# Attention in two passes of scores: row maxima first, then transposed scores with the maxima subtracted on TensorE

## The edit

Scores are computed twice. The first pass is as before in shape (queries on partitions) and in steps of 512 keys for both heads at once; VectorE only takes maxima of it. The negated maxima of a pair, as two bfloat16 parts, and the constant of the far side are turned into rows (`mrow`) on TensorE. The second pass, 20 steps behind, computes 128 keys by 512 queries for both heads, adds band and `mrow` rows in PSUM by further matmuls, and ScalarE's exponential writes P in the layout that the products with V read. Row sums come from a matmul with ones; their inverse is exp(-ln(sum)) on ScalarE. V is kept twice, with the constant of either side added. The band of P is computed a third time by `pe_window`. The absolute sums of the feed-forward weights move to the projections, their scaling to GpSimd, the DMA issues of the bands to the sync engine, and the load of Wo to the end of the projections. New lines, cut to the core (`pe_rel` as before, per 2 x 192 columns; `pe_mrow` turns `mcol` with 4 matmuls of 128 columns and ScalarE copies the result; `act_window` is an exponential of 384 columns; `pe_band` as the end of the old `pe_av`):

```diff
+    def kinds(self, g, u):
+        r = u - 4 * g
+        if r <= -2:
+            return ((1, 0, 512),)
+        if r >= 3:
+            return ((0, 0, 512),)
+        c = 128 * (r + 1)
+        return tuple(k for k in ((0, 0, c), (2, c, c + 128), (1, c + 128, 512)) if k[1] < k[2])
...
+        s = self.sem
+        for i in range(0, ABS_AT, 2):
             e.wait_ge(s["proj_ps"], i + 1)
             e.activation(self.proj_dst(i), self.bank(i % 8), AF.Copy,
                          scale=1.0 if i < 32 else 0.125).then_inc(s["proj_act"], 1)
+        for i in range(64):
+            e.wait_ge(s["a_in%d" % (i % 3)], 16 * (i // 3 + 1))
+            w = self.wst[:, i % 3 * 1024: i % 3 * 1024 + 1024]
+            e.activation(w, w, AF.Abs, accum_out=self.wsum[:, i:i + 1]).then_inc(s["w_abs"], 1)
+    def sp_abs(self, e):
+        s = self.sem
+        e.wait_ge(s["z_out"], 16 * 5)
+        e.wait_ge(s["wq_in"], 64)
+        for i in range(64):
+            if i >= 3:
+                e.wait_ge(s["w_abs"], i - 2)
+            self.load_w(e, i, s["a_in%d" % (i % 3)])
...
+            c = tt * D + hf * 512
+            for dst, rv in ((self.vh, self.rv64), (self.vl, self.rv0)):
+                v = e.tensor_add(dst[:, c:c + 512].rearrange("p (h d) -> p h d", d=64),
+                                 self.bank(i % 8).rearrange("p (h d) -> p h d", d=64),
+                                 bass.AP(rv, 0, [[64, 128], [0, 8], [1, 64]]))
+            v.then_inc(s["proj_dve"], 1)
...
+    def pe_first(self, e, T):
+        s = self.sem
+        pr, st = divmod(T, 16)
+        tl, c = divmod(st, 4)
+        t = (pr // 8) * 4 + tl
         w0, w1 = self.window(t)
...
+        base = 128 * t - 32
+        a, b = max(base + w0, 512 * c), min(base + w1, 512 * c + 512)
+        if st == 0:
+            e.wait_ge(s["c_skew%d" % (pr % 3)], 32 * (pr // 3 + 1))
+        last = [None, None]
+        for hp in range(2):
+            j = 2 * T + hp
             if j >= 3:
...
+                e.wait_ge(s["mx"], j - 2)
+            hs = slice(hp * 64, hp * 64 + 64)
+            p = (pr % 8) * S
+            last[hp] = e.matmul(self.rbank(j), self.qt[hs, p + t * 128: p + t * 128 + 128],
+                                self.kt[hs, p + c * 512: p + c * 512 + 512], start=True, stop=a >= b)
+        if a < b:
+            for hp in range(2):
+                cb = (hp * 4 + tl) * WIN + a - base
+                last[hp] = e.matmul(self.rbank(2 * T + hp)[:, a - 512 * c: b - 512 * c], self.ident[:, :],
+                                    self.cb[pr % 3][:, cb: cb + b - a], start=False, stop=True)
+        for hp in range(2):
+            last[hp].then_inc(s["r_ps"], 1)
...
+    def pe_second(self, e, pr, u):
+        s = self.sem
+        g, p = pr // 8, (pr % 8) * S
+        j = self.ej["S", pr, u]
+        q = self.q0(pr)
+        last = [None, None]
+        for hp in range(2):
+            if j + hp >= 3:
+                e.wait_ge(s["e_done"], j + hp - 2)
+            hs = slice(hp * 64, hp * 64 + 64)
+            e.matmul(self.ebank(j + hp), self.kt[hs, p + u * 128: p + u * 128 + 128],
+                     self.qt[hs, q:q + 512], start=True, stop=False)
+        for tl in range(4):
+            d = u - 4 * g - tl
+            if abs(d) > 1:
+                continue
+            r0, r1, w0, w1 = ((96, 128, 0, 32), (0, 128, 32, 160), (0, 32, 160, 192))[d + 1]
+            for hp in range(2):
+                cb = (hp * 4 + tl) * WIN
+                e.matmul(self.ebank(j + hp)[r0:r1, tl * 128:tl * 128 + 128],
+                         self.cb[pr % 3][:, cb + w0:cb + w1], self.ident[:, :], start=False, stop=False)
+        if u == 0:
+            e.wait_ge(s["e_done"], self.ej["M", pr, 0] + 1)
+        for kind, c0, c1 in self.kinds(g, u):
+            for hp in range(2):
+                r = slice(hp * 64, hp * 64 + 3)
+                o = pr % 2 * 512
+                last[hp] = e.matmul(self.ebank(j + hp)[:, c0:c1], self.sel[kind][r, :],
+                                    self.mrow[r, o + c0:o + c1], start=False, stop=(c1 == 512))
+        for hp in range(2):
+            last[hp].then_inc(s["e_ps"], 1)
...
+    def pe_window(self, e, pr, i):
+        s = self.sem
+        hp = i // 2
+        j = self.ej["W", pr, i]
+        hs, r = slice(hp * 64, hp * 64 + 64), slice(hp * 64, hp * 64 + 2)
+        e.wait_ge(s["e_done"], j - 2)
+        for k in range(2):
+            tl = i % 2 * 2 + k
+            t = (pr // 8) * 4 + tl
+            w0, w1 = self.window(t)
+            o = self.ebank(j)[:, k * WIN + w0:k * WIN + w1]
+            q, kb = self.q0(pr) + tl * 128, (pr % 8) * S + 128 * t - 32
+            cb, mr = (hp * 4 + tl) * WIN, pr % 2 * 512 + tl * 128
+            e.matmul(o, self.qt[hs, q:q + 128], self.kt[hs, kb + w0:kb + w1], start=True, stop=False)
+            e.matmul(o, self.ident[:, :], self.cb[pr % 3][:, cb + w0:cb + w1], start=False, stop=False)
+            m = e.matmul(o, self.mrow[r, mr:mr + 128], self.onesb[r, 0:w1 - w0], start=False, stop=True)
+        m.then_inc(s["e_ps"], 1)
...
+    def pe_av(self, e, pr, u):
+        s = self.sem
+        e.wait_ge(s["e_done"], self.ej["S", pr, u] + 2)
+        if u == 0 and pr:
+            e.wait_ge(s["nrm"], pr)
+            e.wait_ge(s["ln"], 2 * pr - 1)
+        vb, pb = u * D + (pr % 8) * 128, (16 * pr + u) % NPT * 1024
+        for kind, c0, c1 in self.kinds(pr // 8, u):
+            v = self.vl if kind else self.vh
+            for hp in range(2):
+                e.matmul(self.psc[hp * 64:hp * 64 + 64, c0:c1], v[:, vb + hp * 64:vb + hp * 64 + 64],
+                         self.pt[:, pb + hp * 512 + c0:pb + hp * 512 + c1], start=(u == 0 and c0 == 0), stop=False)
+            for hp in range(2 if kind == 2 else 0):
+                e.matmul(self.psc[hp * 64:hp * 64 + 64, c0:c1], self.dmix[:, :],
+                         self.pt[:, pb + hp * 512 + c0:pb + hp * 512 + c1], start=False, stop=False)
+        for hp in range(2):
+            m = e.matmul(self.psm[hp * 64:hp * 64 + 64, :], self.onesb[:, 0:64],
+                         self.pt[:, pb + hp * 512:pb + hp * 512 + 512], start=(u == 0), stop=(u == 15))
+        m.then_inc(s["avs"], 1)
...
+        for T in range(NSTEP + 1):
+            a, st = divmod(T, 16)
+            b, u = divmod(T - LAG, 16)
+            if 0 <= b < NPAIR:
+                self.pe_second(e, b, u)
+            if a < NPAIR:
+                self.pe_first(e, T)
+            if a + 1 < NPAIR and st < 4:
+                self.pe_rel(e, a + 1, st)
+            if 0 <= b < NPAIR and u < 4:
+                self.pe_window(e, b, u)
+            if 1 <= a <= NPAIR and st == 2:
+                self.pe_mrow(e, a - 1)
+            if T == WS_AT + 2:
+                j = self.ej["ws", 0, 0]
+                e.wait_ge(s["e_done"], j - 2)
+                e.wait_ge(s["w_sc"], 1)
+                e.matmul(self.ebank(j)[:, 0:2], self.onesf[:, :], self.sw[:, 6:8],
+                         start=True, stop=True).then_inc(s["e_ps"], 1)
+            if u == 0 and b >= 1:
+                self.pe_av(e, b - 1, 15)
+                self.pe_band(e, b - 1)
+            if 0 <= b < NPAIR and u >= 2:
+                if u == 2:
+                    self.pe_av(e, b, 0)
+                self.pe_av(e, b, u - 1)
...
+    def act_exp(self, e, pr, u, hp):
+        s = self.sem
+        j, n = self.ej["S", pr, u] + hp, 16 * pr + u
+        e.wait_ge(s["e_ps"], j + 1)
+        if n >= NPT:
+            e.wait_ge(s["avs"], n - NPT + 1)
+        o = n % NPT * 1024 + hp * 512
+        e.activation(self.pt[:, o:o + 512], self.ebank(j), AF.Exp).then_inc(s["e_done"], 1)
...
+    def act_ln(self, e, pr):
+        s = self.sem
+        e.wait_ge(s["avs"], 16 * pr + 16)
+        if pr:
+            e.wait_ge(s["nrm"], pr)
+        e.activation(self.rec[:, :], self.psm[:, :], AF.Ln).then_inc(s["ln"], 1)
+    def act_inv(self, e, pr):
+        s = self.sem
+        e.wait_ge(s["ln"], 2 * pr + 1)
+        e.activation(self.rec[:, :], self.rec[:, :], AF.Exp, scale=-1.0).then_inc(s["ln"], 1)
...
+        for T in range(NSTEP + 2):
+            a, st = divmod(T, 16)
+            b, u = divmod(T - LAG, 16)
+            if 0 <= b < NPAIR:
+                self.act_exp(e, b, u, 0)
+            if u == 1 and b >= 1:
+                self.act_ln(e, b - 1)
+            if 0 <= b < NPAIR:
+                self.act_exp(e, b, u, 1)
+            if u == 1 and b >= 1:
+                self.act_inv(e, b - 1)
+            if a + 1 < NPAIR and st < 4:
+                self.act_rel(e, a + 1, st)
+            if 0 <= b < NPAIR and u < 4:
+                self.act_window(e, b, u)
+            if 1 <= a <= NPAIR and st == 2:
+                self.act_mrow(e, a - 1)
+            if T == WS_AT + 2:
+                j = self.ej["ws", 0, 0]
+                e.wait_ge(s["e_ps"], j + 1)
+                e.activation(self.sw[:, 8:10], self.ebank(j)[:, 0:2], AF.Copy).then_inc(s["e_done"], 1)
...
+    def dve_max(self, e, T):
```

(251 more changed lines are left out.)

538 lines of the change are left out of this document (147 added, 391 removed).

## The program it belongs to

```python
# attention, per batch row: S = 2048, D = 1024, H = 16 heads of dk = 64
Q = (x @ Wq.T).reshape(B, S, H, dk)          # K and V in the same way
rel_idx = jnp.clip(pos[None, :] - pos[:, None], -32, 32) + 32
scores = jnp.einsum('bihd,bjhd->bhij', Q, K) * inv_sqrt_dk
scores = scores + jnp.einsum('bihd,ijd->bhij', Q, rel_k_emb[rel_idx]) * inv_sqrt_dk
attn = jax.nn.softmax(scores, axis=-1)
ctx = jnp.einsum('bhij,bjhd->bihd', attn, V) + jnp.einsum('bhij,ijd->bihd', attn, rel_v_emb[rel_idx])
x = layernorm(x + ctx.reshape(B, S, D) @ Wo.T + b_o)
# then a feed-forward part with 4096 hidden channels: activations quantised to 8 bits, weights
# to -1, 0, 1 by their mean absolute value, a convolution over 3 tokens and silu between them
x = layernorm(x + bit_linear(silu(depthwise_conv1d(bit_linear(x, w1))), w2))
```

## Where the time went without the edit

| what | us |
|---|---|
| time, median of 3 | 2695.94 |
| time of the profiled execution | 2696.93 |
| its span on the slowest core | 2695.4 |
| TensorE busy | 1681.5 (62%) |
| VectorE busy | 1542.3 (57%) |
| ScalarE busy | 1049.9 (39%) |
| GpSimd busy | 983.4 (36%) |

### One profiled run, no edit

How to read it: one execution, slowest core, us unless ns; L and a number is a source line. 1 busy time by engine, 2 the same in 40 slices (tenths; PEclk the granted TensorE clock), 3 DMA queues, 4 the chain that set the end, 5 groups by cost and what they waited for, 6 DMA issues and landing times.

```text
span 2695.4 us, 26331 instructions; the slowest of 8 cores (2681.7 to 2695.4 us)
## 1 busy us (share of the span) xinstructions
PE 1681.5 (62%) x6418; PEld 604.0 (22%) x6418; DVE 1542.3 (57%) x2631; ACT 1049.9 (39%) x2076; POOL 983.4 (36%) x1310
## 2 busy tenths in 40 slices
PE   5994666667654555455564456655536686886865
PEld 2440111212111111111111112112222233333322
DVE  1134555566655554445554456655857777878782
ACT  0105666665554544445454445540003222232210
POOL 2002222223577777688877884332200000000000
PEclk9995555556555555555555556567768898898978
DMA  9207999997888889877888787777440010211112
GB/s 157 41 0 155 203 215 212 219 222 146 156 169 143 156 150 157 155 136 163 149 166 153 134 166 145 145 125 201 139 128 0 9 32 24 88 38 55 55 53 96
DMA packets 691408, 340.64 MB, mean 126 GB/s; under 512 B 628153, under 2 KB 648634, under 8 KB 690746
## 3 DMA queue, kind: packets, MB, share of 16 engines
q1 hardware_dynamic: 657082, 280.22, 50.6%
q0 software_dynamic: 34176, 58.74, 12.2%
HBM read 143.31 MB, written 52.96 MB: 73 GB/s over the span
## 4 chain that ended last, share of the span: by engine, by line
PE 23%; POOL 22%; DVE 17%; issue 12%; SPq 11%; DMA 9%; ACT 5%; DVEq 0%; POOLq 0%; ACTq 0%
SPq L676 9%; POOL wst L632 8%; POOL w L634 6%; PE pss L834 6%; DMA f_d<-fbuf 4%; PE pss L851 4%; DVE mx L470 3%; PE pss L254 3%; ACT p L421 3%; PE pss L329 3%; POOL pw L571 2%; DVE acc L975 2%; POOL pw L573 2%; PE pss L262 2%; SPq L688 1%
## 5 line engine op out<-in xcount | busy, mean ns | idle before, releaser
L470 DVE TENSOR_REDUCE mx<-pss 128x1 f32<-128x96 f32 (+8 forms) x752 | 638.7, 879 | 628.4 <-PE pss L329 390.3
L329 PE MATMUL pss<-kt,qt 64*128 64x512 bf16 x1024 | 523.5, 579 | 650.5 <-ACT p L421 513.0
L421 ACT ACTIVATE p<-pss,nb 128x96 bf16<-128x96 f32 (+8 forms) x752 | 622.9, 836 | 568.0 <-DVE nb L487 379.6
L834 PE MATMUL pss<-xqt,w1q 128*128 128x512 bf16 x1024 | 262.0, 415 | 102.8 <-DVE h L953 102.8
L329 PEld LDWEIGHTS pss<-kt,qt 64*128 64x128 bf16 x1024 | 87.1, 106 | 910.1 <-issue 894.5
L901 ACT ACTIVATE h<-pss,cb,cw 128x512 f32<-128x512 f32 x128 | 98.8, 776 | 420.8 <-PE pss L834 348.0
L851 PE MATMUL pss<-w2s,xq 128*128 128x512 fp8e4 x768 | 217.4, 394 | 27.1 <-DVE y L1023 13.0
L632 POOL TENSOR_SCALAR wst<-wst 128x1024 f32<-128x1024 f32 x64 | 233.1, 3643 | 0.6 <-ACT wst L456 0.2
L350 PE MATMUL psc<-pt,v 128*64 128x512 bf16 x1024 | 224.6, 587 | 9.5 <-DMA pt<-p 9.1
L634 POOL TENSOR_SCALAR w<-wst 128x1024 bf16<-128x1024 f32 x64 | 177.8, 2778 | 9.9 <-POOL wst L632 9.9
L834 PEld LDWEIGHTS pss<-xqt,w1q 128*128 128x128 fp8e4 x1024 | 104.3, 104 | 251.9 <-issue 155.8
(11 more groups left out here) (139 smaller groups left out, 2167.2 us busy)
## 6 DMA issues: line engine op xcount, KB each, us to landing
wst<-w_in SPq DMA_DIRECT2D x128, 512.0 KB, 4.9
w2s<-w2q_d SPq DMA_DIRECT2D x32, 512.0 KB, 3.7
f_d<-fbuf POOLq DMA_DIRECT2D x64, 192.0 KB, 6.4
cbuf<-f_d POOLq DMA_DIRECT2D x64, 192.0 KB, 4.6
u_d<-pw POOLq DMA_DIRECT2D x64, 192.0 KB, 6.4
xr<-x_in SPq DMA_DIRECT2D x16, 512.0 KB, 4.0
x_d<-xr SPq DMA_DIRECT2D x16, 512.0 KB, 2.6
y<-x_d SPq DMA_DIRECT2D x16, 512.0 KB, 7.9
```

The lines of the kernel that those rows point to most:

```text
L329: m = e.matmul(o[:, bk * 512:bk * 512 + 512], self.qt[hs, p * S + t * 128: p * S + t * 128 + 128], self.kt[hs, p * S + c0: p * S + c0 + 51 ...
L421: a = e.activation(self.p[:, n % 3 * S + c0: n % 3 * S + c1], self.pss[j % 3][:, c0 % 1024: c0 % 1024 + c1 - c0], AF.Exp, bias=self.nb[:, ...
L470: r = e.reduce_max(mx[:, col:col + 1], self.pss[j % 3][:, c0 % 1024: c0 % 1024 + c1 - c0], axis=AX)
L834: m = e.matmul(self.f1bank(f), self.w1q[:, kc * DH + hc * 128: kc * DH + hc * 128 + 128], self.xqt[:, kc * S + b * 512: kc * S + b * 512 + ...
```

## On the chip

Run time went up by 6.6%.

The kernel after takes 2869.55 us (median of 4 runs, 2855.91 to 2885.84) against 2696.68 us before: a ratio of 1.0664, 95% interval 1.0566 to 1.0762. It is slower by 6.6%, and the forecast of 2,290 us is missed by 580 us. Times in this text are medians of all executions of a kernel; the ratios are of its fast executions alone, since in some executions one die is granted a lower clock than the other.

What follows compares the result with a forecast made beforehand. The prediction took ScalarE to bound attention at 28 us per pair, about 36 with handoffs, TensorE's clock rising. Sum: 225 until attention, 45 to fill, 32 x 36 = 1,150, 870 for the rest: 2,290 us, range 2,160 to 2,530.

Steps and rivals of the forecast that it cites:

- a clock near 0.8 to 0.9: Attention: TensorE, short of time at the low clock, would be busy nearly always and so granted 0.8 to 0.9.
- the 36 us per pair: Attention: ScalarE's pace of 28 us, brought to about 36 by handoffs through three PSUM banks; 32 pairs make 1,150 us.
- The strongest way to the other side: Attention: small contractions keep the half clock or row-half pairs do not overlap; 50 us or more per pair, 2,740; slower 0.07.
- two matmuls in the two row halves would not overlap: Attention: the rival's other branch, TensorE needing 50 us or more per pair, about 2,740 us; slower in all 0.07.
- 51 us per pair at the low clock and 26 at the full one: TensorE in attention: 16 steps of five overlapping matmul pairs at 0.44 us, 35 us, plus 16 for windows, bands, small matmuls.
- ScalarE at 28 us per pair as the limit: Attention: 32 exponentials of about 0.68 us, 22 us, plus some 6 for evictions, windows, logarithm and inverse.
- handoffs: Attention: passing work through three PSUM banks would bring ScalarE's 28 us per pair to about 36.
- TensorE's work would be the price: Attention: each step has five pairs of 512-column matmuls, before it was two; 51 us per pair at the low clock.
- The start: Before the first product with V: 225 us until attention, then 45 to fill with first maxima and relative scores.
- the end: After attention: 870 us for the rest, the earlier load of Wo saving some 15 us.

## Afterwards

### Why the prediction was wrong

**The cause.** The kernel after takes 53.7 us for a pair (two heads and 512 queries, 32 pairs in all) where the kernel before took 49.1. It is slower because TensorE paces attention in it and was left, for most of the stage, at the lower of its two clock levels (1.2 of 2.4 GHz) although it was busy all the time: 993 of 1,000 us from 300 to 1,300 us, at a mean clock of 0.55. Only the rows of one matmul had to change to see what that costs: with the matmuls that subtract the maxima contracting 64 rows instead of 3 (61 of them zero, no more columns) the same kernel took 2255.75 us at a clock of 0.97, 614 us less. By an estimate about a hundred of these (2 x 0.11 us x 512 steps) come from two changes of the array's split per step that went away with it (explained below); with 32 rows, where no change of split goes away, the gain was 419 us.

**The step that failed.** The prediction said that a TensorE that is short at the low clock "would be busy nearly always, so I expect a clock near 0.8 to 0.9". It was busy nearly always, and the clock stayed near one half. With it went the 36 us per pair that the sum was made of: at 53.7 us the 32 pairs cost 566 us more, nearly all of the 580 us by which the forecast was missed. That expectation was read off two stretches of 128-row matmuls, the projections (1.00) and the feed-forward part (0.84), and carried over to 64-row and 3-row ones. The Trainium skill's page "TensorE: Matmul & The Clock Gate" tells the same story in its section "What's actually happening": a block sets the clock by how busy TensorE has been recently, and activity releases the throttle. This case's trace does not bear that out if busy means the profile's busy time; the measurement decides.

**What the runs showed in its place.** The clock moved with the rows that the matmuls contract, and rows that hold only zeros were enough. With 3, 32, 33 and 64 rows in the matmuls for the maxima it was 0.55, 0.83, 0.88 and 0.97 from 300 to 1,300 us, and the kernel took 2869.55, 2450.84, 2315.08 and 2255.75 us. With those matmuls left at 3 rows but both score passes over 128 rows (each head then gets the sum of two) the clock was 1.00 and the time 2465.07 us, even though the scores of the two heads then ran one after the other. So it is not the 3-row matmuls alone. With the row sums' matmuls, which contract 128 rows, left out for 14 of 16 key blocks the clock fell to 0.50, which fits. The steps from 3 to 32 rows and from 33 to 64 change nothing but the rows; whether the clock follows rows, cells of the array or something else that goes along with them was not separated, and no rule follows from five runs.

**The strongest way to the other side came true, and was given 7%.** The prediction had named it: small contractions leave the clock at one half, TensorE needs 50 us or more per pair, 2,740 us. Measured: 56.9 us per pair where the clock was at 0.50, and 53.7 on average, as short stretches at 1.00 come in between. It had named 64-row and 3-row contractions together; with 64 rows in the maxima the scores kept their 64 and the clock was 0.97, so 64 rows do not hold it at one half by themselves. The alternative named with it, that two matmuls in the two row halves would not overlap, did not happen: two times 512 columns took 0.40 us there at the low clock, against 0.43 in the column halves.

**TensorE's work was mis-sized.** The prediction took 51 us per pair at the low clock and 26 at the full one. The trace has 56.9 at a clock of 0.50, and with 64 rows at 0.97 TensorE was still busy for 33.3 us in each pair (1,031.9 of 1,082.7 us over 31 pairs). What it lacked at the low clock are the changes of split: a matmul takes a certain number of rows by columns of the array, its split, and a group that uses another split than the group before it starts 0.54 to 0.57 instead of 0.43 us after it, four times in a step (128 keys), 16 steps in a pair, so about 4 x 0.11 x 16 = 7 us. The Trainium skill's page "TensorEngine Tiling (Array Packing)" states under "Key Properties" that changing the tiling mode drains TensorE. This trace agrees with a delay, of about 0.11 us each; that it is a drain is not shown. At the full clock the halving was too much: a change of split still costs 0.10 us there, and short matmuls do not halve either (those of 192 columns start 0.27 us apart at the low clock and 0.19 at the full one). Taking two of the four changes out (33 rows instead of 32) took the kernel from 2450.84 to 2315.08 us; by an estimate from the gaps (2 x 0.1 us x 512 steps) 102 us of these are theirs, and the clock rose from 0.83 to 0.88 as well.

**TensorE, not ScalarE, sets the pace even at the full clock.** The prediction had ScalarE at 28 us per pair as the limit. An exponential of 512 columns took 595 ns without the accumulator, not 0.68 us, and with 64 rows at a clock of 0.97 TensorE was still busy 952 of 1,000 us and ScalarE 630, which is 22 us per pair; TensorE waited 24 us in these 1,000 for VectorE's maxima and 19 for ScalarE's exponentials.

**What held.** That TensorE's work would be the price: with the matmuls for 14 of 16 row sums left out the kernel took 2744.66 us, 125 less, TensorE still busy 997 of 1,000 us. The start (the first product with V at 283 us, forecast 270) and the end (856 us, forecast 870) were close. That the kernel with 64 rows took 2255.75 us, where 2,290 were forecast for the change itself, is luck: the forecast had 36 us per pair from ScalarE's 28 and handoffs, and the 34.9 us measured are TensorE's.

### What to carry to other kernels

A TensorE that the profile calls 99% busy may still run at half its clock: before more matmul work is traded for other engines' time, do not carry the granted clock of a stretch of 128-row matmuls over to short contractions, but read it in a stretch of matmuls of the same shape, or measure one. A matmul with a short contraction costs no more columns when it is filled with zero rows up to the split of its neighbours; here that took 614 us off a kernel of 2,870. A change of split between two groups costs about 0.1 us, so putting matmuls of one split next to each other is worth trying; no run here reordered them.

### What the hardware showed that was not expected

- The granted clock stayed at 0.50 in stretches in which TensorE was busy without a break, for example from 1,708 to 1,816 us, then went to 1.00 from 1,824 to 1,856 us with the same kinds of matmul and still hardly a gap, and fell back by 1,860. What let it rise there is open.
- A change of split costs about the same time at both clocks: 0.54 against 0.43 us at 0.50, 0.32 against 0.22 us at 1.00.
- The step from 32 to 33 contracted rows changes the split: the distance between two groups fell from 0.32 to 0.23 us, and the whole kernel gained 136 us.
